# Decoder layer on one core: query-tile shifts of the cross attention moved to VectorE over both batches, with row normalisation and a key copy moved to ScalarE

## The diff under test

All four query tiles are shifted by VectorE, with maximum, addition, sum and reciprocal each one instruction over both batches (128 by 1024) in place of two; ScalarE's exponential of a query tile is one instruction too. The shifting matmuls and the bf16 identity go. Banks are released to TensorE by the addition (`shift_done`) and no longer by the exponential of a query tile. The normalisation of the next rows and the copy of the first key tile's transposes go from VectorE to ScalarE, behind the split of the next context. The exponential of query tile 3 is written at the end of the iteration, behind the copy of tile 0's transposes; in the loop this is the order of before.

```diff
-        self.q_max, self.q_maxv = sb("q_max", [P, 2, XH], BF16), sb("q_maxv", [P, 2, XH])
+        self.q_max = sb("q_max", [P, 2, 2, XH])
...
+        def proj_heads(s):
+            return ps[:, 2 * (s % 2):2 * (s % 2) + 2, :].rearrange("p b (h d) -> p b h d", d=HW)
+        def e_heads(s):
+            return e[:, s, :, :].rearrange("p b (h d) -> p b h d", d=HW)
...
                 def divide(i, n, b):
-                    pool.wait_ge(inv_done, 8 * i + 2 * n + b + 1)
+                    pool.wait_ge(inv_done, 4 * i + n + 1)
...
                 def exp_q(i, n):
-                    for b in range(2):
-                        if n in vector_shifts:
-                            ...
-                            act.activation(e[:, n, b, :], e[:, n, b, :], ACT.Exp).then_inc(exp_done, 1)
-                        else:
-                            ...
-                            act.activation(e[:, n, b, :], proj_bank(n, b), ACT.Exp).then_inc(exp_done, 1)
+                    act.wait_ge(shift_done, 4 * i + n + 5)
+                    act.activation(e[:, n, :, :], e[:, n, :, :], ACT.Exp).then_inc(exp_done, 2)
...
+                def normalise(i, terms):
+                    act.wait_ge(ln_step, terms)
+                    rows = x1[:, bass.ds(i, 1), :]
+                    act.activation(rows, rows, ACT.Identity, bias=ln_shift[:, bass.ds(i, 1)],
+                                   scale=ln_scale[:, bass.ds(i, 1)]).then_inc(x1_ready, 1)
...
                 def iteration(i, first, last):            # ScalarE
                     if not first:
-                        exp_q(i - 1, 3)
                         copy_q(i - 1, 1, (1,))
...
                     exp_k(i, 3)
                     if not last:
                         split_ctx(i + 1)
+                        normalise(i + 1, 5 if first else 10)
+                    copy_k(i, 0)
                     exp_q(i, 0)
                     copy_k(i, 1)
...
                     copy_q(i, 0)
+                    exp_q(i, 3)
...
-                def max_q(i, n):
-                    for b in range(2):
-                        dve.wait_ge(p_done, 16 * i + 8 + 2 * n + b + 1)
-                        ...
-                        dve.tensor_reduce(top, rows, AX.X, ALU.max, negate=True).then_inc(qmax_done, 1)
-                        if n in vector_shifts:
-                            ...
+                def shift_q(i, n):
+                    dve.wait_ge(p_done, 16 * i + 8 + 2 * n + 2)
+                    dve.tensor_reduce(q_max[:, n % 2, :, :], proj_heads(n), AX.X, ALU.max, negate=True).then_inc(qmax_done, 1)
+                    dve.wait_ge(qmax_done, 4 * i + n + 1)
+                    dve.tensor_tensor(e_heads(n), proj_heads(n),
+                                      q_max[:, n % 2, :, :].unsqueeze(3).broadcast_to([P, 2, XH, HW]),
+                                      ALU.add).then_inc(shift_done, 1)
                 def sum_q(i, n):
-                    for b in range(2):
-                        ...
+                    dve.wait_ge(exp_done, 16 * i + 8 + 2 * n + 6)
+                    dve.tensor_reduce(q_sum[:, n, :, :], e_heads(n), AX.X, ALU.add).then_inc(sum_done, 1)
+                    dve.wait_ge(sum_done, 4 * i + n + 1)
+                    dve.reciprocal(q_inv[:, n, :, :], q_sum[:, n, :, :]).then_inc(inv_done, 1)
...
                 def iteration(i):                         # VectorE
                     max_k(i, 0)
                     copy_q(i - 1, 1, (0,))
                     sum_q(i - 1, 3)
                     max_k(i, 1, (0,))
                     copy_q(i - 1, 2, (0,))
                     max_k(i, 1, (1,))
                     fold_sums(i - 1)
                     max_k(i, 2)
                     max_k(i, 3)
-                    copy_k(i, 0)
-                    max_q(i, 0)
+                    shift_q(i, 0)
                     invert_k_sums(i)
-                    if not last:
-                        normalise(i + 1)
-                    max_q(i, 1)
+                    shift_q(i, 1)
                     sum_q(i, 0)
-                    max_q(i, 2)
+                    shift_q(i, 2)
                     sum_q(i, 1)
-                    max_q(i, 3)
+                    shift_q(i, 3)
                     sum_q(i, 2)
...
                 def project_k(i, j):
+                    if j < 2:
+                        pe.wait_ge(shift_done, 4 * i + j + 3)
                     for b in range(2):
-                        pe.wait_ge(exp_done, 16 * i + 2 * j + b + 1)
+                        if j >= 2:
+                            pe.wait_ge(exp_done, 16 * i + 2 * j + b + 1)
...
                 def project_q(i, n):
+                    if n >= 2:
+                        pe.wait_ge(shift_done, 4 * i + n + 3)
                     for b in range(2):
-                        pe.wait_ge(exp_done, 16 * i + 8 + 2 * n + b + 1)
+                        if n < 2:
+                            pe.wait_ge(exp_done, 16 * i + 8 + 2 * n + b + 1)
...
-                def shift_q(i, n):
-                    for b in (range(2) if n in tensor_shifts else ()):
-                        pe.wait_ge(qmax_done, 8 * i + 2 * n + b + 1)
-                        pe.matmul(proj_bank(n, b).rearrange("p (h d) -> p h d", d=HW), identb[:, :],
-                                  q_max[:, b, :].unsqueeze(2).broadcast_to([P, XH, HW]), start=False, stop=True,
-                                  skip_group_check=True).then_inc(shift_done, 1)
```

More of the change, by code:

```diff
@@ L94, in low_part, with attention_phase @@
     return pool.tensor_tensor(split[rows], raw[rows], split[rows].bitcast(F32), ALU.subtract)
-def attention_phase(nc, semaphores, ps, ident, identb, zeroed, x_d, xT_d, wT_d, b_d, bo_d, bv_d, y1, stats, cross, xwT_d,
+def attention_phase(nc, semaphores, ps, ident, zeroed, x_d, xT_d, wT_d, b_d, bo_d, bv_d, y1, stats, cross, xwT_d,
                     xwv_d, xwoT_d, xbo_d, ctx_d):
@@ L253, in attention_gpsimd @@
             pool.memset(ident[:, :], 0.0).then_inc(zeroed, 1)
-            pool.memset(identb[:, :], 0.0).then_inc(zeroed, 1)
+            pool.wait_ge(zeroed, 1)
+            pool.affine_select(out=ident[:, :], in_=ident[:, :], compare_op=ALU.not_equal, fill=1.0, base=0,
+                               pattern=[[-1, P]], channel_multiplier=1).then_inc(zeroed, 1)
             pool.wait_ge(zeroed, 2)
[L256 to L259, removed]
             def low_x(t):
@@ L690, in attention @@
                 if first:
-                    pe.wait_ge(zeroed, 4)
+                    pe.wait_ge(zeroed, 2)
                 for u in range(4):
@@ L742, in attention_phase, with cross_phase @@
     return attention_sync, attention_gpsimd, attention_scalar, attention_vector, attention_tensor
-def cross_phase(nc, semaphores, ps, attention, ident, identb, x1, stats, cross, ctx_d, ctxT_d, out_y, norm, ffn_weights,
+def cross_phase(nc, semaphores, ps, attention, ident, x1, stats, cross, ctx_d, ctxT_d, out_y, norm, ffn_weights,
                 ffn_w_in, g_d, xT_hi, xT_lo):
@@ L776, in cross_phase @@
         k_max, k_sum, k_inv = cross.small.k_max, cross.small.k_sum, cross.small.k_inv
-        q_max, q_maxv, q_sum, q_inv = cross.small.q_max, cross.small.q_maxv, cross.small.q_sum, cross.small.q_inv
+        q_max, q_sum, q_inv = cross.small.q_max, cross.small.q_sum, cross.small.q_inv
         half_ones, ones_step = cross.half_ones, cross.ones_step
         half_sum, half_diff, var, sq, mean, ln_root, ln_scale, ln_shift = cross.small.ln
-        vector_shifts, tensor_shifts = [0, 2], [1, 3]
         soon, late = slice(0, PAIRS - 4), slice(PAIRS - 4, PAIRS)
@@ L809, in cross_phase @@
             "p_done", "kmax_done", "qmax_done", "xshift_done", "xexp_done"))
-        vshift_done = sem("vshift_done")
         sum_done, inv_done, q_ready = sem("sum_done"), sem("inv_done"), sem("q_ready")
@@ L949, in exp_q @@
                 def exp_q(i, n):
-                    for b in range(2):
-                        if n in vector_shifts:
-                            k = vector_shifts.index(n)
-                            act.wait_ge(vshift_done, 2 * len(vector_shifts) * i + 2 * k + b + 1)
-                            act.activation(e[:, n, b, :], e[:, n, b, :], ACT.Exp).then_inc(exp_done, 1)
-                        else:
-                            k = tensor_shifts.index(n)
-                            act.wait_ge(shift_done, 2 * len(tensor_shifts) * i + 2 * k + b + 1)
-                            act.activation(e[:, n, b, :], proj_bank(n, b), ACT.Exp).then_inc(exp_done, 1)
+                    act.wait_ge(shift_done, 4 * i + n + 5)
+                    act.activation(e[:, n, :, :], e[:, n, :, :], ACT.Exp).then_inc(exp_done, 2)
                 def copy_k(i, j):
@@ L1016, in iteration, with early_rows @@
                     copy_q(i, 0)
-                attention_scalar(act, lambda: layer_norm_root(1, soon), lambda: split_x(0), exp_k)
+                    exp_q(i, 3)
+                def early_rows():
```

(46 more changed lines are left out.)

## What the kernel has to compute

```python
x = layernorm(x + self_attention(x))
q = einsum('bcn,oc->bon', x,   Wq).reshape(b, 8, 64, 512)   # c = 64 rows, n = 512 features
k = einsum('bcn,oc->bon', ctx, Wk).reshape(b, 8, 64, 512)
v = einsum('bcn,oc->bon', ctx, Wv).reshape(b, 8, 64, 512)
q = softmax(q, axis=-2) * 64 ** -0.5                        # over the 64 entries of a head
k = softmax(k, axis=-1)                                     # over the 512 features
context = einsum('bhdn,bhen->bhde', k, v)
out = einsum('bhde,bhdn->bhen', context, q).reshape(b, 512, -1)
out = einsum('bcn,oc->bon', out, Wo) + bo
x = layernorm(x + out / max(norm(out), 1e-12) * g * 8)
x = layernorm(x + (silu(x @ Wg.T) * (x @ Wu.T)) @ Wd.T)
```

## Baseline

| | before |
|---|---|
| time, median of 3 | 1032.75 us (1031.83 to 1032.78) |
| profiled execution | 1032.26 us, span 1030.5 us |
| granted TensorE clock, mean | 0.996 of full speed |
| TensorE busy | 1001.2 us (97%) |
| VectorE busy | 747.1 us (73%) |
| ScalarE busy | 570.5 us (55%) |
| GpSimd busy | 454.1 us (44%) |

### One profiled run, no edit

How to read it: one execution, slowest core, us unless ns; L and a number is a source line. 1 busy time by engine, 2 the same in 40 slices (tenths; PEclk the granted TensorE clock), 3 DMA queues, 4 the chain that set the end, 5 groups by cost and what they waited for, 6 DMA issues and landing times. The chain is left out here.

```text
span 1030.5 us, 23629 instructions
## 1 busy us (share of the span) xinstructions
PE 1001.2 (97%) x8276; PEld 745.4 (72%) x8276; DVE 747.1 (73%) x1416; ACT 570.5 (55%) x1178; POOL 454.1 (44%) x428
## 2 busy tenths in 40 slices
PE   7999999999998999999999999997999999999997
PEld 6888988888876666666666666665777777777774
DVE  3664575366679999999999999996685685685633
ACT  5443433443467777777777777764434434434423
POOL 3552333242244555555555555554454454453222
PEclk9999999999999999999999999998999999999999
DMA  8212201211312222222223222210000000000001
GB/s 270 55 46 42 61 20 41 61 36 45 61 43 52 67 66 66 66 66 66 66 71 75 73 66 66 66 26 1 1 2 21 0 20 20 0 20 21 1 22 41
DMA packets 61634, 49.24 MB, mean 48 GB/s; under 512 B 36768, under 2 KB 46752, under 8 KB 61600
## 3 DMA queue, kind: packets, MB, share of 16 engines
q1 hardware_dynamic: 61360, 48.59, 18.4%
q10 hardware_dynamic: 240, 0.20, 0.1%
HBM read 31.99 MB, written 4.19 MB: 35 GB/s over the span
## 5 line engine op out<-in xcount | busy, mean ns | idle before, releaser
L880 POOL TENSOR_TENSOR e<-e,q_inv 128x512 f32<-128x512 f32 x128 | 130.9, 1043 | 135.1 <-DVE q_inv L1078 135.1
L1497 POOL TENSOR_TENSOR h_lo<-h,h_hi 128x256 f16<-128x256 f32 x112 | 77.3, 692 | 183.3 <-ACT h_hi L1543 182.3
L280 POOL TENSOR_TENSOR prob<-prob,neg_max 128x512 f32<-128x512 f32 x64 | 67.5, 1075 | 178.7 <-DVE neg_max L491 178.5
L1284 PEld LDWEIGHTS ps<-ident,e 128*128 128x128 f32 x1024 | 114.4, 141 | 40.1 <-issue 23.8
L1284 PE MATMUL ps<-ident,e 128*128 128x128 f32 x1024 | 134.9, 275 | 4.8 <-ACT ekT L963 2.1
L1539 ACT ACTIVATE gate<-ps 128x256 f32<-128x256 f32 x112 | 42.9, 383 | 173.8 <-PE ps L1732 173.7
L1644 DVE TENSOR_TENSOR h<-ps,gate 128x256 f32<-128x256 f32 x112 | 45.3, 405 | 102.9 <-ACT gate L1539 102.9
L1732 PE MATMUL ps<-x2T_hi,wg 128*128 128x256 f16 x448 | 105.3, 275 | 3.7 <-DVEq L1579 3.6
L1732 PE MATMUL ps<-x2T_lo,wg 128*128 128x256 f16 x448 | 105.2, 275 | 0.0
L1732 PE MATMUL ps<-x2T_hi,wu 128*128 128x256 f16 x448 | 104.6, 274 | 0.0
L1732 PE MATMUL ps<-x2T_lo,wu 128*128 128x256 f16 x448 | 104.6, 274 | 0.0
(11 more groups left out here) (208 smaller groups left out, 2493.2 us busy)
## 6 DMA issues: line engine op xcount, KB each, us to landing
c_raw<-in_ctx SPq DMA_DIRECT2D x32, 256.0 KB, 3.8
x_raw<-y SPq DMA_DIRECT2D x64, 128.0 KB, 2.3
xb<-in_x SPq DMA_DIRECT2D x8, 512.0 KB, 3.4
ctxT<-in_ctxT SPq DMA_DIRECT2D x32, 128.0 KB, 2.4
k_diag<-kT SPq DMA_DIRECT2D x61, 64.0 KB, 2.4
xT<-in_xT SPq DMA_DIRECT2D x7, 512.0 KB, 3.4
out<-result SPq DMA_DIRECT2D x7, 512.0 KB, 2.7
wg<-in_wgT SPq DMA_DIRECT2D x14, 128.0 KB, 2.8
```

Source lines behind the costliest of these rows:

```text
L280: pool.tensor_tensor(scores, scores, neg_max[:, s, :].unsqueeze(2).broadcast_to([P, HC, L]), ALU.add).then_inc(shift_done, 1)
L880: pool.tensor_tensor(es, es, q_inv[:, n, b, :].unsqueeze(2).broadcast_to([P, XH, HW]), ALU.mult)\
L1284: ins = pe.transpose(t_bank(b)[:, P * r:P * r + P], e[:, slot, b, P * r:P * r + P], ident[:, :])
L1497: pool.tensor_tensor(h_lo[:, f, :], h[:, f % 2, :], h_hi[:, f, :], ALU.subtract).then_inc(h_ready, 1)
```

## On the chip

Slower: a run takes 3.7% more time than it did.

| | before | changed |
|---|---|---|
| time, median | 1032.76 us | 1070.65 us (1069.68 to 1072.00) |
| ratio to before, 95% interval | | 1.037 (1.0352 to 1.0388) |
| span of the profiled execution | 1030.5 us | 1069.2 us |
| mean granted TensorE clock | 0.996 | 0.980 |
| VectorE busy | 747.1 us | 730.5 us |

The kernel got 3.7% slower. The direction was forecast, the size was not: 1050 us was named, 1059 at most.

What follows compares the result with a forecast made beforehand. A cross-attention ring through TensorE, VectorE and GpSimd bounds each pair; net +2.1 us less 0.8 absorbed leaves +1.3 per pair, 18 to 20 us over 14 to 15 pairs: 1050 us, range 1034 to 1059.

Steps and rivals of the forecast that it cites:

- the ring: Cross-attention, 24.7 us a pair: TensorE's tile 1 projection, VectorE's reductions, GpSimd's tile 3 division, then TensorE to the next tile 1.
- The shifting matmuls taken out of TensorE: Two pairs of shifting matmuls leave TensorE, some 0.4 us a pair; none was said to lie on the ring.
- What was moved off VectorE: Key copy and 1.2 us normalisation fall where VectorE waits for tile 1's projection, 0.88 us already; only that wait grows.
- The price of the additions against the merging: Cross-attention, per pair: additions and waits for both batches, less what merging and a vanished pause give back; net +2.1 us.
- waiting until both batches of tile 1 are projected: On the ring, VectorE waits for both batches of query tile 1: about +0.5 us a pair.
- the additions for tiles 1 and 3: Four half-tile additions on VectorE, on the ring, at about 0.61 us each: +2.4 us a pair.
- the wait for both batches' sums ahead of the division: GpSimd starts query tile 3 only after both batches' sums: about +0.6 us a pair.
- merging gave back: Eleven merged pairs of VectorE instructions save fixed cost and dependent steps: about 1.1 us a pair given back.
- VectorE's pause ahead of the keys' maximum: The 0.3 us that VectorE idles before the keys' maximum was said to go.
- What TensorE absorbs: Further round the ring, TensorE's waits behind key exponentials and GpSimd absorb about 0.8 us, leaving +1.3 us per pair.
- Fill and drain: Where the cross-attention stage fills and drains, the loss was put at slightly less than in the other pairs.

## Review

### Why the prediction had the direction right and the size wrong

The main cause of the 37.9 us is that VectorE received two more additions per pair, for query tiles 1 and 3, in the one stretch in which the other engines wait for it. With those two tiles shifted by TensorE again and everything else as changed, the kernel took 1038.0 us in place of 1070.7; that gives 32.6 of the 37.9 us back.

**What bounds the stage: right.** The prediction said that one ring closes a pair: from the maximum of query tile 1 through VectorE's run of reductions to GpSimd's division of tile 3, and on through TensorE to the next tile 1. The pair went from 24.7 to 26.6 us, and the whole difference lies in VectorE's part of the ring, 13.12 to 15.04 us. From the division of tile 3 on it is 11.57 us in both kernels. The shifting matmuls taken out of TensorE (2 times 0.44 us per pair, by the distance to the next transposes) shortened no part of the ring.

**What was moved off VectorE brings nothing: right.** The prediction said that the 1.2 us normalisation and the 1.3 us key copy fall where VectorE waits anyway. That wait rose from 0.88 to 2.94 us. With both put back on VectorE the kernel took 1073.2 us (1068.1 to 1073.3) against 1070.7 (1069.7 to 1072.0), and its pairs still took 26.6 us where the clock held.

**The price of the additions against the merging: right in kind, 0.3 us short.** The prediction had VectorE's part 2.1 us longer, 0.5 of that for waiting until both batches of tile 1 are projected; in the traces this 0.5 (0.74 to 1.21 us from the projection's start to the maximum, 563.79 to 564.53 and 585.79 to 587.00) lies outside VectorE's run, so 1.6 us was forecast for the run and 1.92 measured. Term by term, from start to start: the additions for tiles 1 and 3 cost 2.4 us as forecast, the wait for both batches' sums ahead of the division 0.6 as forecast, and merging gave back 1.0 where 1.1 was forecast. The missing 0.3 is VectorE's pause ahead of the keys' maximum, which the prediction said would go. It stayed (0.31 us before, 0.26 after, 0.32 with one instruction per batch), although the key projection that it reads had ended 0.7, 2.8 and 4.1 us earlier, so it does not depend on TensorE. It stands where VectorE's hardware loop turns over. The last pair is written out behind the loop, and there the same instruction starts without a pause in both kernels:

```profile
673.07 0.20 DVE L1078 RECIPROCAL q_inv<-q_sum 128x8 f32<-128x8 f32 x1
673.26 1.29 DVE L1057 TENSOR_REDUCE k_max<-ps 128x1 f32<-128x512 f32 x2
...
707.38 0.25 DVE L1080 RECIPROCAL q_inv<-q_sum 128x16 f32<-128x16 f32 x1
707.57 1.29 DVE L1064 TENSOR_REDUCE k_max<-ps 128x1 f32<-128x512 f32 x2
```

The first two lines are of the kernel before, the last two of the changed one. So the pause belongs to the loop's turn, which no change of this work takes away; no run was made to isolate it.

**What TensorE absorbs: the first step of the sum that failed.** The prediction let waits of TensorE further round the ring absorb 0.8 us a pair. That took all the waits behind the exponentials, averaged over the pairs, as recoverable. From the division of tile 3 to its transposes the time fell from 2.18 us (577.65 to 579.83 before) to 2.10 (575.43 to 577.53), from there to the next projection of tile 0 from 2.86 (579.83 to 582.69) to 2.65 (577.53 to 580.18), and from there to the output matmuls from 1.34 (558.01 to 559.35) to 1.18 (580.18 to 581.36): 0.45 us together. TensorE's waits for the exponentials of the keys fell from 5.9 us in 19 waits to 2.3 in 10 over the same 260 us, and did not vanish. The 0.45 us only pays for the later maximum of tile 1, 0.47 us. So the pair grew by 1.92 us and not 1.3; over 14 middle pairs that is 27 us where the prediction had 18 to 20 in all.

**The clock: the step that was missing.** Nothing in the prediction allowed for TensorE's clock. Before, TensorE was idle for more than a fraction of a microsecond only once in this stage (1.8 us, near its start), and the clock stood at 1.00 until the drain. After, it waits 1.7 us in every pair ahead of tile 2's transposes, and in 8 of the 14 pairs behind the first matmuls then start 0.43 us apart in place of 0.23, which makes the pair 27.5 us and not 26.6. In each of the eight the granted clock fell 1.2 to 1.7 us behind the end of this wait. Filling that wait with six useless matmuls brought the clock back to 1.00, each of those pairs to 26.6 us, and the kernel from 1070.7 to 1063.0 us. So 7.7 of the 37.9 us are the price of the lower clock that the idle time brings; they go away with the additions too, and the 32.6 above contain them.

**Fill and drain: forecast as slightly less, in truth more.** The first pair costs 0.6 us more and the last 0.4 beyond the middle ones, and from the last key sums to the first feed-forward matmul it takes 34.6 us in place of 31.2, with a granted clock down to 0.77 in the window from 740 to 760 us (0.86 before, from 700 to 720). With tiles 1 and 3 shifted by TensorE again this last stretch takes 32.6 us, so 2.0 of its 3.4 us come from the additions too; what makes up the rest stays open.

The sum, in spans: 26.9 us for 14 pairs at 1.92, 7.4 for the clock in eight of them, 1.0 at the first and last pair, 3.4 in the drain: 38.7, as the spans differ.

**The merging.** One could blame the whole-tile instructions, since each step then waits for both batches; for this kernel as a whole that is wrong. With all four tiles on VectorE and one instruction per batch it took 1100.9 us, 30 more than with merged ones. For the instructions themselves the Trainium skill ("VectorE: DVE Perf Modes", section "The TRN2 errata — SBUF-src ops pay a fixed extra latency per instruction") gives a float32 addition of N columns as (N + 151) / 0.96 ns; the traces agree, with 692 ns at 512 columns and 1224 at 1024, both read from PSUM. Its 157 ns of fixed part is more than back-to-back instructions save by merging, since consecutive additions and reductions overlap: four reductions of 512 columns took 2.48 us, not four times 0.68.

### What to carry to other kernels

Before moving work between engines, find the ring that closes one turn of the loop and ask of each instruction whether it lies in the stretch where its engine is waited for or in the one where it waits: here VectorE's total fell and the kernel slowed, since 2.5 us left its waiting time and two additions entered its run. Count a wait as absorbing slack only after laying the new starts along the ring; an average of waits says too much. And when an engine that fed TensorE without a break becomes the bound, add the clock to the sum, and look at the granted clock by windows and at the distance between matmuls before explaining the rest.

### What the runs showed of the hardware that was not expected

- Waits of TensorE of 1.7 us, once per pair of 26.6 us with two shorter ones, were enough for the clock to fall to 1.2 GHz in 8 of 14 equal pairs; the other six had the same wait and kept 2.4 GHz. Where the normalisation and the key copy were on VectorE again, the same wait stood in every pair and the clock fell in 11 of 14. With a wait of 3.1 us per pair (one instruction per batch) it fell in most pairs, and the mean clock of the run was 0.963.
- Useless matmuls in such a wait pay: 90 of them more in the kernel, 7.7 us less.
- A busy TensorE can hide the loss. Matmuls at the lower clock count as busy for longer, so the kernel that was 37.9 us slower, and has 64 matmuls fewer, shows 1003.3 us busy against 1001.2.
- The normalisation of one row block, 128 by 512 elements in float32, took VectorE 0.50 to 0.55 us in the two places outside the hardware loop and 1.21 inside it, where the block is picked by the loop's index (1.62 when it was put back into the changed kernel). ScalarE took 0.81 to 0.82 us outside and 0.84 inside. Why VectorE's differs was not tested.
